# A fused attention and expert layer: the row sorting is moved beside the first row maxima, the scatters are cut into groups of six, and two expert slots are loaded before the attention stage ends

### What does this kernel compute?

```python
xn = layernorm(x)
# attention: 16 heads of 16, full softmax over 1024 keys, plus relative key
# and value terms for the nine keys within 4 of the query
logits = xn @ gate_w + gate_b                  # 8 experts
top_w, top_idx = top_k(softmax(logits), 2)     # two experts for each token
top_w = top_w / top_w.sum(-1, keepdims=True)
h = silu(xn @ w1[e]) * (xn @ w3[e])            # 256 -> 1024
moe = sum over the two experts of top_w * (h @ w2[e])
out = x + attention(xn) + moe
```

### Which lines change?

The sorting leaves the projections and becomes a class that the attention stage calls. The choice of two experts per token (`choose`) runs on VectorE between the maxima of group 0, the counting matmuls go into a bank of the first pass with group 1's maxima, and some 39 small steps (`settle`) run one at a time behind every second maximum from group 2 on. The tiles of group 0 are taken in another order, first all heads of the first four query tiles, so that its maxima go out in two halves and the second pass begins after the first. The near-key tiles of GpSimd begin behind group 4's maxima instead of group 0's, and each three of them are followed by their six scatters. The stores' buffers now lie in the memory of the experts' third weight, so the attention stage need not begin behind all stores. At the end of attention the rows and the third weight of slots 0 and 1, and the first two weights of slot 1, are loaded as their buffers come free.

```diff
+    w2s = sb("w2s", [P, 2, FC, E])
+    area = w2s[:].rearrange("p u f e -> p (u f) e").rearrange("p (a b) e -> p a (b e)", a=4)
...
+        part=[held["area"][:, i].bitcast(F16).rearrange("p (a t) -> p a t", a=2 * KC) for i in range(PARTS)],
+        vrow=held["area"][:, 2].rearrange("p (i e) -> p i e", i=CT), rows=held["rows"],
...
-                    if n == 3:
+                    if n == NC - 2:
                         for p in range(PARTS):
                             sp.wait_ge(st_part[p], 16 * 2 * KC * 2)
                         load_stack(sp, dr, stacks, 0, 0, 0, stacks["in1"])
-                        load_stack(sp, dr, stacks, 0, 0, STACK, stacks["in2"])
-                        load_stack(sp, dr, stacks, 1, 1, 0, stacks["in1"])
...
+    def gates(self, act):
+
+        act.wait_ge(self.gap_ok, 1)
+        self.nc.scalar.activation(self.eg[:], self.gap[:], ACT.Exp).then_inc(self.eg_ok, 1)
+
+    def count(self, pe, before, total):
+
+        pe.wait_ge(self.chosen_ok, 1)
+        chosen = self.chosen[:].rearrange("p n e -> p (n e)")
+        self.nc.tensor.matmul(before, self.tri[:], chosen, start=True, stop=True)
+        return self.nc.tensor.matmul(total, self.ones[:], chosen, start=True, stop=True)
+
+    def keep_counts(self, before, total):
+
+        self.nc.scalar.copy(self.counts[:, 0].rearrange("p n e -> p (n e)"), before)
+        self.nc.scalar.copy(self.counts[:, 1].rearrange("p n e -> p (n e)"), total).then_inc(self.count_ok, 1)
...
+        then(nc.vector.tensor_scalar(self.iota_k[:], self.iota_i[:, 0:T // TS], float(TS), None, ALU.mult))
+        for k, src in ((0, self.logits), (1, rest)):
+            then(nc.vector.tensor_reduce(m[:, k, :], src[:], AX.X, ALU.max))
+            then(nc.vector.tensor_tensor(self.eq, src[:], over_x(m[:, k, :]), ALU.is_equal))
+            then(nc.vector.scalar_tensor_tensor(out=self.cand, in0=self.eq, scalar=-float(X), in1=over_n(iota_e[:]),
+                                                op0=ALU.mult, op1=ALU.add))
+            then(nc.vector.tensor_reduce(first[:, k, :], self.cand, AX.X, ALU.min))
+            then(nc.vector.tensor_scalar_add(first[:, k, :], first[:, k, :], float(X)))
+            then(nc.vector.tensor_tensor(hot[:, k], over_n(iota_e[:]), over_x(first[:, k, :]), ALU.is_equal))
+            if k == 0:
+                then(nc.vector.scalar_tensor_tensor(out=rest[:], in0=hot[:, 0], scalar=FAR, in1=self.logits[:],
+                                                    op0=ALU.mult, op1=ALU.add))
+        nc.vector.tensor_tensor(self.chosen[:], hot[:, 0], hot[:, 1], ALU.add).then_inc(self.chosen_ok, 1)
+        nc.vector.tensor_tensor(self.gap[:], m[:, 1, :], m[:, 0, :], ALU.subtract).then_inc(self.gap_ok, 1)
...
+        KMAX = T // TS
+        dve.wait_ge(self.eg_ok, 1)
+        then(nc.vector.tensor_scalar_add(self.sg[:], eg[:], 1.0))
+        yield
+        then(nc.vector.tensor_copy(meta[:, :, 3], first[:, 0, :]))
+        yield
...
+        dve.wait_ge(self.count_ok, 1)
+        total = self.counts[:, 1]
+        then(nc.vector.tensor_copy(scan[:, 0], total))
+        yield
+        a, step = 0, 1
+        while step < NT:
+            then(nc.vector.tensor_copy(scan[:, 1 - a, 0:step, :], scan[:, a, 0:step, :]))
+            yield
+            then(nc.vector.tensor_tensor(scan[:, 1 - a, step:, :], scan[:, a, step:, :], scan[:, a, 0:NT - step, :], ALU.add))
+            yield
+            a, step = 1 - a, 2 * step
...
+        then(nc.vector.tensor_copy(self.table[:], slot_expert[0:1, :]))
+        yield
+        nc.vector.tensor_copy(self.dst[:], self.where[:].rearrange("p k n -> p n k")).then_inc(self.dst_ok, 1)
...
+    AHEAD = 46
+    LEADS = [AHEAD - XS] + [min(12 + 2 * (g - 1), 20) for g in range(1, NG)]
+    TURN0, TURN1 = 22, 59
+    HALF = X1 // 2
+    FIRST_ROWS = 2 * MROWS * HG
+    COUNT_AT, SETTLE_AT = 1, 2
+    NEAR_AT, BATCH = 4, 3
...
+        def first_passed(g, n):
+
+            if g == 0 and n < TURN0:
+                return XS + LEADS[0] + -(-(2 - LEADS[0]) * (n + 1) // TURN0)
+            if g == 0:
+                return XS + 2 + min(-(-XS * (n + 1 - TURN0) // (TURN1 - TURN0)),
+                                    XS + max(0, -(-(LEADS[1] - 2) * (n + 1 - TURN1) // (XS - TURN1))))
+            more = LEADS[min(g + 1, NG - 1)]
+            return min(NG * XS, XS * (g + 1) + LEADS[g] + -(-(XS + more - LEADS[g]) * (n + 1) // XS))
...
+        def tile_of(n):
+
+            return n // CT % HG, n // HALF * CT + n % CT
...
+                def half_maximum(u, half):
+
+                    sp.wait_ge(mt_ok, half + 1)
+                    for j in range(MROWS):
+                        for h in range(HG):
+                            row = (j * HG + h) * TB + half * CT
+                            sp.dma_start(qs[SIDE + j:SIDE + j + 1, u, h, half * CH:(half + 1) * CH].rearrange("o (i t) -> o i t", t=P),
+                                         mt[row:row + CT, :]).then_inc(m_in, 16)
...
-                    sp.dma_start(ws[:, m], a[expert].rearrange("(k p) f -> p k f", p=P)).then_inc(ws_in[m], 16)
+                load_split(0, 0)
+                load_split(0, 1)
                 for u in range(2):
                     sp.wait_ge(sent[u], 16 * NT)
-                sp.dma_start(xr[:, 0], dr["xs"].rearrange("(s i p) e -> s p i e", p=P, i=ST)[0]).then_inc(x_in[0], 16)
+                sp.dma_start(xr[:, 0], slot_rows[0]).then_inc(x_in[0], 16)
+                sp.wait_ge(mx_ok, NG * X1)
+                sp.wait_ge(vx_ok, NG)
+                load_second(0)
+                sp.dma_start(xr[:, 1], slot_rows[1]).then_inc(x_in[1], 16)
+                load_second(1)
+                for m in range(2):
+                    sp.wait_ge(wl_ok, NPC * (m + 1))
+                    load_split(1, m)
...
+                pool.wait_ge(stores["st_rows"], 32 * NC)
+                pool.wait_ge(stores["st_v"], 16 * NC)
+                for t in range(2):
+                    load_window(pool, dr, t, qw[:, t, :], kw[:, t, :], win_in[t])
+                pool.wait_ge(route.dst_ok, 1)
                 load_rows(0)
                 load_rows(1)
-                for t in range(2):
-                    load_window(pool, dr, t, qw[:, t, :], kw[:, t, :], win_in[t])
                 for t in range(NT):
 
-                    pool.wait_ge(mparts_ok, t // 3 + 1)
+                    if t % BATCH == 0:
+                        pool.wait_ge(mparts_ok, NEAR_AT + 2 + t // BATCH)
                     products(t, t % 2, t // 2)
                     fold(t, t % 2)
                     if t < NT - 2:
                         load_window(pool, dr, t + 2, qw[:, t % 2, :], kw[:, t % 2, :], win_in[t % 2])
                     add_to_band(t, t % 2)
-                for t in range(NT):
-                    send(t)
+                    if t % BATCH == BATCH - 1 or t == NT - 1:
+                        for r in range(t // BATCH * BATCH, t + 1):
+                            send(r)
...
+                def pass1(at):
+
+                    tile, half = at // 2, at % 2
+                    g, u, buf = tile // X1, tile // X1 % 2, tile % B1
+                    h, i = tile_of(tile % X1)
                     if half == 0:
-                        if n == MT or n == 0 and isinstance(g, int) and g == 1:
-                            after(pe, mt_ok, g)
-                        after(pe, mx_ok, g * X1 + n - B1 + 1)
+                        if tile % X1 == 0:
+                            pe.wait_ge(in1[u], 16 * N_STACK * (g // 2 + 1))
...
+                def rows_first():
+
+                    pe.wait_ge(mparts_ok, 1)
+                    nc.tensor.transpose(po[:, 0:P // 2].bitcast(F16), mparts[:].rearrange("p j h i -> p (j h i)"),
...
+                        if g == 0 and n == HALF - 1:
+                            dve.wait_ge(mx_ok, HALF)
+                            parts(slice(0, CT), 0)
+                        if g == 0 and n == HALF + 1:
+                            route.choose(dve)
+                        if g >= SETTLE_AT and n % 2 == 0 and (g > SETTLE_AT or n > CT):
+                            dve.wait_ge(route.chain, route.steps)
+                            next(settling, None)
                     dve.wait_ge(mx_ok, (g + 1) * X1)
-                    link(nc.vector.tensor_scalar(mparts[:, 0], mx[:], -1.0 / ONE, None, ALU.mult), 1)
-                    link(nc.vector.scalar_tensor_tensor(out=mparts[:, 1], in0=mx[:], scalar=-1.0 / ONE, in1=mparts[:, 0],
-                                                        op0=ALU.mult, op1=ALU.subtract), 2)
...
-                load_split(1, 0)
-                load_split(1, 1)
-                load(1, 1)
...
```

More of the change, by code:

```diff
@@ L164, in norm_and_project @@
         wsum_ok, wsum_in = sem("wsum_ok"), [sem(f"wsum_in{i}") for i in range(2)]
[L165 to L169, removed]
+        part, vrow = stores["part"], stores["vrow"]
+        qrow, krow = (stores["rows"][:, i, :, 0:E] for i in range(2))
         pT = ps("pT", [P, 2, CH])
```

(193 more changed lines are left out.)

254 lines of the change are left out of this document (85 added, 169 removed).

### What does the profiler show before the change?

The page is one execution under the profiler, slowest core; times in us unless marked ns, Lnnn a source line. Parts: engine busy times, 40 slices in busy tenths (PEclk is TensorE's granted clock), DMA queues, the critical chain, the costliest instruction groups (busy, mean ns, idle before and its releaser), DMA issues. The chain is left out here.

```text
span 1870.0 us, 35274 instructions
## 1 busy us (share of the span) xinstructions
PE 1691.5 (90%) x13755; PEld 1020.6 (55%) x13755; DVE 1443.2 (77%) x2538; ACT 1099.8 (59%) x2130; POOL 825.3 (44%) x595
## 2 busy tenths in 40 slices
PE   5977689999999997789996999999999999999991
PEld 3755023333333332223333788878887888878881
DVE  3535978888888885378873899998999899997652
ACT  3646057888888884368885455445455455445540
POOL 3000177788888886600012454445544454432110
PEclk9988579999999998589998999999999999999996
DMA  5997256975566653523113677777777777766645
GB/s 160 353 297 256 85 125 164 245 203 140 140 150 150 161 128 122 157 46 50 25 52 113 229 239 250 236 225 235 247 247 227 237 229 255 242 190 192 204 137 188
DMA packets 195719, 342.68 MB, mean 183 GB/s; under 512 B 33360, under 2 KB 145888, under 8 KB 187360
## 3 DMA queue, kind: packets, MB, share of 16 engines
q1 hardware_dynamic: 159232, 212.61, 39.8%
q0 software_dynamic: 27744, 106.84, 19.0%
q10 hardware_dynamic: 8576, 20.97, 3.2%
HBM read 277.27 MB, written 62.83 MB: 182 GB/s over the span
## 5 line engine op out<-in xcount | busy, mean ns | idle before, releaser
L913 DVE CUSTOM_DVE_ANT_0 t_seen<-t_s,hide 128x1024 bf16<-128x1024 f32 x512 | 608.5, 1223 | 132.3 <-PE t_s L777 94.2
L1032 ACT ACTIVATE t_pr<-t_s 128x512 f32<-128x512 f32 x1024 | 558.0, 606 | 162.5 <-PE t_s L791 91.3
L777 PE MATMUL t_s<-ks,qs 48*128 48x512 f16 x1024 | 375.3, 418 | 31.9 <-PEq L199 12.8
L787 PE MATMUL t_s<-qs,ks 50*128 50x512 f16 x1024 | 362.9, 399 | 27.9 <-issue 15.8
L1531 ACT ACTIVATE e_sg<-e_pa,down 128x256 f32<-128x256 f32 x312 | 148.6, 476 | 395.2 <-PE e_pa L1422 386.4
L804 PE MATMUL t_po<-t_pr,t_vx 128*32 128x256 f32 x4096 | 340.6, 406 | 0.1
L1602 DVE SCALAR_TENSOR_TENSOR ks<-big,up,qs 128x512 f16<-128x512 f32 x304 | 310.9, 1033 | 27.9 <-ACT qs L1501 14.7
L1431 PE MATMUL e_py<-e_w2s,e_hT 128*128 128x256 f32 x1248 | 325.0, 383 | 7.8 <-DMA e_w2s<-in_L_ffn_w_dram 6.9
L1360 POOL DMA_INDIRECT expert_sums<-e_y,e_token x78 | 140.3, 1799 | 284.2 <-DMA expert_sums<-e_y,e_token 192.9
L1422 PE MATMUL e_pa<-xh,qs 128*128 128x256 f16 x1248 | 240.3, 274 | 21.2 <-DVE xl L1594 18.4
L787 PEld LDWEIGHTS t_s<-qs,ks 50*128 50x128 f16 x1024 | 90.0, 94 | 278.7 <-ACT t_pr L1032 156.9
(11 more groups left out here) (239 smaller groups left out, 1984.8 us busy)
## 6 DMA issues: line engine op xcount, KB each, us to landing
big<-in_L_ffn_w_dram SPq DMA_DIRECT2D x78, 1024.0 KB, 5.0
e_w2s<-in_L_ffn_w_dram SPq DMA_DIRECT2D x39, 1024.0 KB
big<-k_rows POOLq DMA_DIRECT2D x32, 1152.0 KB, 9.6
e_vs<-v_rows POOLq DMA_DIRECT2D x32, 1152.0 KB, 5.9
big<-in_L_ffn_w_dram ACTq DMA_DIRECT2D x16, 1024.0 KB, 8.1
qs<-q_parts SPq DMA_DIRECT2D x96, 128.0 KB, 4.2
ks<-k_parts SPq DMA_DIRECT2D x96, 128.0 KB, 6.3
slot_rows<-t_zero SPq DMA_DIRECT2D x13, 780.0 KB, 15.1
```

What stands on the lines that cost most here:

```text
L777: last = nc.tensor.matmul(s1[:, buf, half * CH:(half + 1) * CH], qs[lows, u, h, i * P:(i + 1) * P], ks[lows, u, h, half * CH:(half + 1) * ...
L787: last = nc.tensor.matmul(s2[:, bank, :], ks[highs, u, h, i * P:(i + 1) * P], qs[highs, u, h, half * CH:(half + 1) * CH], start=True, stop ...
L913: nc.vector.tensor_tensor_reduce(out=seen[:, buf, :], in0=s1[:, buf, :], in1=c["hide"][:, (TB - 1 - i) * P:(TB - 1 - i) * P + L], scale=1. ...
L1032: nc.scalar.activation(pr[:, k % BP, n % HG], s2[:, turn(u, n)], ACT.Exp, scale=SPREAD ** -2).then_inc(exp_ok, 1)
```

### What were the times without the change?

| what | value |
|---|---|
| time, median of three | 1870.79 us (1869.52 to 1872.08) |
| the profiled execution's own time | 1871.74 us |
| span of the trace | 1870.0 us |
| mean granted clock of TensorE | 0.938 of full speed |
| TensorE busy | 1691.5 us (90%) |
| VectorE busy | 1443.2 us (77%) |
| ScalarE busy | 1099.8 us (59%) |
| GpSimd busy | 825.3 us (44%) |

### Faster or slower?

The kernel now needs 2.1% less time.

| what | before | after |
|---|---|---|
| time, median of ten runs | 1872.05 us (1869.52 to 1883.81) | 1831.48 us (1821.47 to 1847.29) |
| the profiled execution's own time | 1871.74 us | 1830.57 us |
| span of the trace | 1870.0 us | 1828.8 us |
| mean granted clock of TensorE | 0.938 | 0.951 |

The ratio of the times is 0.9787, with a 95% interval of 0.9752 to 0.9822: the change makes the kernel faster, by some 40 us. Both columns come from the comparison on one chip; the 1870.79 us further up are of three runs of before alone.

A forecast was written before the change was run, and what follows sets the result against it. VectorE was taken to set the pace up to the second half where the change acts. The terms 19 - 8 + 40 + 14, about 65 us off 1870.8, gave 1805 us, with a range of 1775 to 1836.

The forecast's parts named there:

- The start: Before group 1's maxima: rows sorted behind the first half of group 0, so those maxima end near 267, 19 us earlier.
- The scatters: In the last attention groups: six scatters after each three near-key tiles, 16 us lost in place of 56, 40 gained.
- The contrary way: Every scatter still costs 0.9 us and GpSimd delays expert weights by 50 us: about 1895 us; chance of slower 0.05.
- The settling steps: Between maxima in groups 2 to 4: some 39 steps, about 13 us of work, of which 8 us were counted as loss.
- The early loads: At the experts: ScalarE's 14.4 us wait for slot 1's weights nearly all goes when they load early, say 14 us.

### Why was the prediction right in its direction and 26 us off in its size?

The measured gain of 40.6 us (1872.05 to 1831.48) has three sources. The start is 24 us shorter, 13 of them since the load of a chunk of tokens no longer stands behind 18 loads of attention's operands. The scatters, in groups of six behind three near-key tiles each (a six), cost 40 us in place of 58 for one train of 64; the traces make that gain 15. And the experts are 9 us shorter. Some 7 us were given back in the attention groups. The forecast of 1805 us counted 65 us of gain, and the main cause of the shortfall is that the sixes still halt the engines that were to work on beside them.

- The step that failed was the scatters: "TensorE has work queued over such a short burst", 16 us lost in place of 56. With the scatters left out, the changed kernel took 1791.4 us against 1831.5, so they still cost 40; with them left out of the kernel before, it took 1816.1 against 1874.6, so there they cost 58. The traces give a gain of 15.0 where the forecast had 40, which is nearly all of the error. Work queued for TensorE was no help, because ScalarE halted, and in several sixes VectorE by itself too: near the end of each six ScalarE had a halt of 1.6 to 3.7 us, 26.9 us in all. At or behind the end of seven of the eleven sixes came a stretch with TensorE's granted clock at 0.50, which is 1.2 GHz, so that groups took up to 51.2 us where 43.86 is their length without scatters.
- What halts the engines is the indirect form. With a plain DMA of the same rows from the same queue, to rows that stand in order, the kernel took 1795.1 us, near the 1791.4 without any; with indirect scatters of 16 bytes a row it took 1831.5, the time of the change itself.
- The contrary way, that every scatter still costs 0.9 us and that GpSimd delays the experts, was right in its first half: 40 us over 64 scatters is 0.62 each, nearer to 0.9 than to the 0.25 of the forecast. Its other half failed: GpSimd's last scatter was at 894.96, 23 us ahead of the last maxima at 918.33, while the forecast had it 10 us behind them, and the way from the last maxima to the first expert matmul was 61.4 us in both kernels.
- The start was sized at 19 us and gave 24.0 (group 1's maxima at 262.35 in place of 286.39), but that it came near was luck. The reason given, sorting beside maxima, gave only 11: from the end of the projections to group 1's maxima VectorE took 97.2 us, where the forecast added up 88. The other 13 came from a wait that the forecast did not see, although it stood in the old trace: VectorE waited 17.3 us for a chunk of tokens, and the change moved the 18 loads ahead of it to later. With the 18 loads put back in front of it the kernel took 1845.6 us, 14.1 more than the change, and the wait was 19.1 us.
- The settling steps, the small steps that finish the sorting, were charged 8 us and cost 0.9. That was right only for the order in which the change has them: with the near-key tiles of GpSimd begun at group 0, the scatters in one train and the slots loaded late, groups 2 to 4 took 169.3 us in place of 132.2 and the kernel 1901.7. VectorE's settling steps took 38.2 us there in place of 10.7, since eight of them waited for GpSimd's 5 us instructions.
- The early loads were sized at 14 us and gave 9.2. The 14.4 us that this rested on were a wait of ScalarE for slot 1's weights; TensorE itself had waited 6.9 us for slot 0's third weight. Both waits are gone, but 4.5 us of a wait of TensorE for relative values took their place, part of it for their DMA. With the loads put back late the expert stage took 860.5 us in place of 849.1.
- Not foreseen, and not explained: the groups without scatters take 43.86 us where they took 43.30 before, 6 us over eleven groups. It is not the later near-key tiles, for with these begun at group 0 the groups took 43.9 too.

The traces give in all 12.9 + 11.2 - 0.9 - 6.2 + 15.0 + 9.2 = 41.2 us. Beside the scatters the terms that were too small and too large nearly cancel, and the time lay 4.5 us inside the upper end of the range, so that a right direction and a range that held do not show that the reasons were right.

### What carries over to other kernels?

Cutting a train of indirect scatters into short pieces hid little of it here (15 to 18 of 58 us), since each piece halted the engines that were to hide it: measure the kernel once without the transfers before taking their cost as hideable. Before an early load is put into a queue, look at what will stand behind it, for here VectorE waited 17 us for a load that stood behind 18 which nobody needed yet. Small vector steps were cheap fillers here only while GpSimd had no long tile under way (10.7 us against 38.2), so a change that moves both must be judged as a pair.

### What did the runs show of the hardware?

In these kernels an indirect scatter from GpSimd's queue slows engines that do not take part in it. At the end of one group of six ScalarE waited 2.97 us, TensorE 1.83 and VectorE 3.71, one beside another, VectorE by the profile for TensorE. From 440 to 870 us ScalarE and VectorE had 25.2 us of waits that no engine of the core released; a plain DMA of the same rows left none, and rows of 16 bytes left 24.9. What in the scatter does it, reading the index list, making the descriptors, the scattered addresses or something else, was not told apart. The Trainium skill, page "SBUF — State Buffer", section "SBUF: two separate sides", has it that TensorE, ScalarE and VectorE's own ports never wait for anyone there. The halts show waits of all three engines, but whether through those ports or not no run tells.

The granted clock fell behind most of these halts: with TensorE busy for 3.29 us between 581 and 587, the granted clock from 587 to 593 was 0.50 (1.2 GHz), with 45 matmuls where 70 had run from 575 to 581, and from 593 to 599 it was 0.98. It fell to 0.50 at or behind the end of seven of the eleven groups of scatters; behind the one that ended at 868.5 us it stayed at 1.00, though ScalarE had waited 2.67 us. The ten runs of the changed kernel follow their clocks too, from 1821.5 us at a mean of 0.958 to 1847.3 at 0.940.

A small VectorE instruction can wait for a whole GpSimd one. With the near-key tiles begun at group 0, a copy of eight columns that takes 0.17 us in the changed kernel took 3.66, and a sum of two 128x256 tiles 4.43 in place of 0.42, each ending within 0.3 us of the end of GpSimd's 5.05 us product. The Trainium skill, page "SBUF — State Buffer", section "SBUF: two separate sides", calls the port pair that the two engines share an exclusive lock, which whoever starts first keeps for the whole instruction. The trace agrees: the sum was started at 381.01 inside GpSimd's stretch from 380.11 to 385.16, and ended at 385.44.
